# Attention on one core: PSUM banks dealt anew between transposed scores and the maxima ring

## The diff under test

`st`, `mx` and their seven banks become one PSUM tensor that is dealt in two ways. In the two attention passes the first three banks hold transposed scores, one head each in turn, and the other four are the ring. Each head's scores have their own semaphore step and their own exponential, of up to 512 columns instead of 1024. Code outside the loop keeps the old split into `st` and `mx`. As the ring now includes a bank that the first projections use, TensorE's wait for the end of these moves ahead of the first maxima units.

```diff
--- before.py
+++ after.py
@@ -44,7 +44,8 @@
 SLOTS = 3
 LEAD = 14
 PER = 4
-RING = 3
+RING = 4
+SINGLES = 3
 PROBS = 8
 E, HID = 8, 512
 HC = HID // P
@@ -94,8 +95,9 @@
 
         m = {}
 
-        m["st"] = ctx.enter_context(nc.psum_tensor("st", [P, 4 * CH], F32))
-        m["mx"] = ctx.enter_context(nc.psum_tensor("mx", [P, RING * CH], F32))
+        eight = ctx.enter_context(nc.psum_tensor("st", [P, 7 * CH], F32))
+        m["st"], m["mx"] = eight[:, 0:4 * CH], eight[:, 4 * CH:7 * CH]
+        m["scores"], m["ring"] = eight[:, 0:SINGLES * CH], eight[:, SINGLES * CH:7 * CH]
         m["po"] = ctx.enter_context(nc.psum_tensor("po", [P, CH], F32))
 
         m["ident"] = sb("ident", [P, P])
@@ -746,8 +748,8 @@
         return chunk_end[g][0] + 3
 
 
-    st = [m["st"][:, 2 * CH * s:2 * CH * (s + 1)].rearrange("p (j q) -> p j q", j=2) for s in range(2)]
-    banks = [m["mx"][:, CH * s:CH * (s + 1)] for s in range(RING)]
+    st = [m["scores"][:, CH * s:CH * (s + 1)] for s in range(SINGLES)]
+    banks = [m["ring"][:, CH * s:CH * (s + 1)] for s in range(RING)]
     po = m["po"]
     qs, ks, vst = m["qs"], m["ks"], m["vst"]
     probs = m["probs"]
@@ -984,6 +986,7 @@
         def _(pe):
 
             pe.wait_ge(projected["v_copied"], B * NCH)
+            pe.wait_ge(projected["rest1"], 2 * B * NCH)
 
         for v in range(LEAD):
             for n in range(PER * v, PER * v + PER):
@@ -995,11 +998,9 @@
         def _(pe):
             pe.sem_inc(pv_done, 4)
 
-            pe.wait_ge(projected["rest1"], 2 * B * NCH)
-
         @block.scalar
         def _(act):
-            act.sem_inc(exp_done, 2)
+            act.sem_inc(exp_done, SINGLES)
             act.sem_inc(o_out, 1)
 
             act.wait_ge(projected["stored"], B * BATCH_STORED)
@@ -1015,26 +1016,28 @@
 
                 pe.wait_ge(mrows_in[qc], M_IN * (g + 1))
 
-            pe.wait_ge(exp_done, 2 * s + pair + 1)
             diagonal = is_causal(g) and kb * P >= qc * CH
-            for jj in range(2):
-                j = 2 * pair + jj
+            for j in (2 * pair, 2 * pair + 1):
+                to = st[(HG * s + j) % SINGLES]
+
+                pe.wait_ge(exp_done, HG * s + j + 1)
                 for c in range(0, P, VW):
-                    mm = nc.tensor.matmul(st[pair][c:c + VW, jj, 0:w], ks[:, slot, j, kb * P + c:kb * P + c + VW],
+                    mm = nc.tensor.matmul(to[c:c + VW, 0:w], ks[:, slot, j, kb * P + c:kb * P + c + VW],
                                           qs[:, slot, qc, j, q0:CH], start=True, stop=not diagonal)
                 for c in range(0, P, VW) if diagonal else ():
-                    mm = nc.tensor.matmul(st[pair][c:c + VW, jj, 0:P], m["identb"][:, c:c + VW], m["mask_kq"][:],
+                    mm = nc.tensor.matmul(to[c:c + VW, 0:P], m["identb"][:, c:c + VW], m["mask_kq"][:],
                                           start=False, stop=True)
-            mm.then_inc(st_ready, 1)
+                mm.then_inc(st_ready, 1)
 
         @block.scalar
         def _(act):
-
-            act.wait_ge(st_ready, 2 * s + pair + 1)
             if pair == 0:
                 act.wait_ge(pv_done, s + 1)
-            nc.scalar.activation(probs[:, (2 * s + pair) % PROBS, :, 0:w], st[pair][:, :, 0:w],
-                                 ACT.Exp).then_inc(exp_done, 1)
+            for j in (2 * pair, 2 * pair + 1):
+
+                act.wait_ge(st_ready, HG * s + j + 1)
+                nc.scalar.activation(probs[:, (2 * s + pair) % PROBS, j % 2, 0:w], st[(HG * s + j) % SINGLES][:, 0:w],
+                                     ACT.Exp).then_inc(exp_done, 1)
 
     def values(s):
         g = pass_of[s]
@@ -1051,7 +1054,7 @@
 
                 pe.wait_ge(o_out, NCH * g + (qc + 1))
 
-            pe.wait_ge(exp_done, 2 * s + 4)
+            pe.wait_ge(exp_done, HG * s + HG + SINGLES)
             for j in range(HG):
                 mm = nc.tensor.matmul(po[VW * j:VW * j + VW, q0:CH], vst[:, slot, kb, j, :],
                                       probs[:, (2 * s + j // 2) % PROBS, j % 2, 0:w],
```

## The program it belongs to

```python
# first attention (causal)
q = query @ wq + query @ Aq @ Bq * LORA_SCALE
k = query @ wk
v = query @ wv + query @ Av @ Bv * LORA_SCALE
q, k, v = split(q), split(k), split(v)          # (2, 16, 1024, 8)
q, k = apply_rope(q, sin, cos), apply_rope(k, sin, cos)
scores = einsum('bhqd,bhkd->bhqk', q, k) / sqrt(dh)
scores = where(causal, -1e9, scores)
out = einsum('bhqk,bhkd->bhqd', softmax(scores), v)
x = layernorm(x + merge(out) @ wo)
# second attention: the same without rotation, low-rank updates and mask
# on layernorm(x); then x + attention, layernorm, eight experts, layernorm
```

## The kernel as it stood

| what | value |
|---|---|
| time, median of 3 runs | 835.63 us (835.62 to 836.09) |
| profiled execution: time, span | 836.05 us, 834.2 us |
| PE (TensorE matmuls) busy | 733.6 us, 88% |
| DVE (VectorE) busy | 645.1 us, 77% |
| ACT (ScalarE) busy | 471.1 us, 56% |
| POOL (GpSimd) busy | 191.0 us, 23% |

### Profiler output for the unedited kernel

The page is one execution under the profiler, slowest core; times in us unless marked ns, Lnnn a source line. Parts: engine busy times, 40 slices in busy tenths (PEclk is TensorE's granted clock), DMA queues, the critical chain, the costliest instruction groups (busy, mean ns, idle before and its releaser), DMA issues. The chain is left out here.

```text
span 834.2 us, 27306 instructions
## 1 busy us (share of the span) xinstructions
PE 733.6 (88%) x11870; PEld 369.9 (44%) x11871; DVE 645.1 (77%) x1363; ACT 471.1 (56%) x588; POOL 191.0 (23%) x337
## 2 busy tenths in 40 slices
PE   3819799999999999988999999999999999750995
PEld 2412355555545555433344444444444442440984
DVE  3839488888877889998899999999999990350564
ACT  1310266566555665656777777777777779510542
POOL 8221112112222121113211110011111111155586
PEclk9965699999999999999999999999999999955998
DMA  5242202112010420210022242020100000333220
GB/s 117 75 126 66 59 14 61 29 36 62 17 46 8 130 55 11 60 48 13 2 60 78 57 149 50 13 46 16 36 26 3 3 3 1 99 117 113 68 84 23
DMA packets 29493, 43.35 MB, mean 52 GB/s; under 512 B 6775, under 2 KB 22280, under 8 KB 28224
## 3 DMA queue, kind: packets, MB, share of 16 engines
q1 hardware_dynamic: 27168, 37.21, 16.4%
q0 software_dynamic: 1600, 3.36, 1.2%
q10 hardware_dynamic: 608, 1.07, 0.6%
HBM read 28.74 MB, written 12.93 MB: 50 GB/s over the span
## 5 line engine op out<-in xcount | busy, mean ns | idle before, releaser
L881 DVE TENSOR_REDUCE a_maxima<-mx 128x1 f32<-128x512 f32 (+3 forms) x896 | 513.1, 626 | 62.2 <-PE mx L871 38.1
L1036 ACT ACTIVATE a_probs<-st 128x1024 f32<-128x1024 f32 x448 | 395.5, 932 | 221.2 <-PE st L1023 110.4
L868 PE MATMUL mx<-ks,qs 96*32 96x512 bf16 (+3 forms) x3584 | 320.4, 372 | 35.5 <-DMA ks<-parts_k 16.8
L1023 PE MATMUL st<-qs,ks 128*32 128x512 bf16 (+3 forms) x3584 | 259.9, 359 | 1.2 <-ACT a_probs L1036 0.8
L1056 PE MATMUL po<-a_probs,vst 128*32 128x512 f32 (+3 forms) x1792 | 212.3, 549 | 0.6 <-ACT a_probs L1036 0.6
L868 PEld LDWEIGHTS mx<-ks,qs 96*32 96x32 bf16 x3584 | 96.9, 97 | 215.9 <-DVE a_maxima L881 100.2
L1023 PEld LDWEIGHTS st<-qs,ks 128*32 128x32 bf16 x3584 | 94.4, 97 | 71.1 <-ACT a_probs L1036 13.5
L841 POOL TENSOR_TENSOR a_mparts<-a_mrows,a_zeros 16x128 bf16<-16x128 f32 x32 | 14.3, 447 | 431.2 <-DVEq L921 431.2
L1056 PEld LDWEIGHTS po<-a_probs,vst 128*32 128x32 f32 x1792 | 53.4, 111 | 38.2 <-ACT a_probs L1036 1.5
L871 PE MATMUL mx<-mask_qk,identb 128*32 128x128 bf16 x1024 | 61.9, 239 | 0.0
L1026 PE MATMUL st<-mask_kq,identb 128*32 128x128 bf16 x1024 | 53.7, 222 | 0.0
(11 more groups left out here) (172 smaller groups left out, 524.1 us busy)
## 6 DMA issues: line engine op xcount, KB each, us to landing
qs<-parts_q SPq DMA_DIRECT2D x48, 192.0 KB
ks<-parts_k SPq DMA_DIRECT2D x48, 192.0 KB
w<-in_L_ffn_w SPq DMA_DIRECT2D x8, 512.0 KB, 7.7
slots<-no_token SPq DMA_DIRECT2D x1, 2955.5 KB, 12.4
moe_taken<-slots SPq DMA_DIRECT2D x23, 128.5 KB, 2.0
parts_q<-a_probs SPq DMA_DIRECT2D x6, 256.0 KB, 4.5
parts_k<-a_probs SPq DMA_DIRECT2D x6, 256.0 KB, 4.5
qs<-a_mparts SPq DMA_DIRECT2D x96, 4.0 KB, 1.8
```

Of the source, the lines that this page charges most:

```text
L868: mm = nc.tensor.matmul(bank(e)[c:c + VW, 0:w], qs[0:MROW, slot, qb // QPC, j, q:q + VW], ks[0:MROW, slot, j, ck * CH:ck * CH + w], start= ...
L881: nc.vector.tensor_reduce(maxima[:, slot, qb // QPC, QPC * j + qb % QPC, ck:ck + 1], bank(e)[:, 0:w], X, ALU.max).then_inc(*release(e))
L1023: mm = nc.tensor.matmul(st[pair][c:c + VW, jj, 0:w], ks[:, slot, j, kb * P + c:kb * P + c + VW], qs[:, slot, qc, j, q0:CH], start=True, st ...
L1036: nc.scalar.activation(probs[:, (2 * s + pair) % PROBS, :, 0:w], st[pair][:, :, 0:w], ACT.Exp).then_inc(exp_done, 1)
```

## Measured

Slower: a run takes 5.7% more time than it did.

The change made the kernel slower: 883.75 us (883.13 to 884.06) against 835.86 us for the kernel before in the same comparison, a ratio of 1.0568, 95% interval 1.055 to 1.0587. The profiled execution after took 883.86 us with a span of 882.0 us, 47.8 us more than the 834.2 us of before.

The account below looks back on a forecast made before the run. TensorE was taken to set the pace in the full passes. Added were 28 us (full steps), 17 us (causal) and 6 us (last steps), less 12 us for the ring: net +39 us, 874 us, range 855 to 898.

Parts of the forecast that it names:

- the full steps: 114 steps with maxima tiles in the full passes, each stalled 0.25 us on TensorE: 28 us more.
- the causal steps: 96 steps with narrower exponentials and extra mask matmuls, taken at 0.18 us each: 17 us more.
- The chain that sets the step: Head 3 waits for head 0's exponential: can start 1.08 us after head 0, due at 0.87, 0.21 us stall per step.
- the 0.04 us: Added to the stall of each full step on TensorE for weights that can't be loaded ahead: 0.04 us.
- The credit for the fourth ring bank: Part of the 78 us that weight loads wait for VectorE comes back, most lying under matmuls: 12 us less.
- The end without maxima units: Last 14 steps, bound by ScalarE at 4 x 0.60 instead of 1.94 us: 0.46 us each, 6 us more.
- The other side: Head 0's exponential released just in time, fourth bank removes real waits: about 823 us; chance of faster 0.07.

## Afterwards

### Why the prediction was right on the cause and the total, and where its terms were off

**The main cause.** The kernel became 47.8 us longer in the profiled span (834.2 to 882.0) because three single banks make the scores of head 3 wait for the exponential of head 0 of the same step. With three score banks against four, both with a ring of three, the span is 889.0 against 832.6 us: 56.4 us for that one bank, and the kernel with four took 834.8 us. With the three banks kept and only head 3 moved behind the values in TensorE's order, the kernel took 831.6 us, slightly less than the 836.1 us of the kernel before in the same comparison. With two banks, where heads 2 and 3 both wait, it took 975.2 us.

**The total.** Forecast were 39 us more, 874 us; measured were 47.9 us more, 883.75 us. With the ring kept at three banks the three score banks cost 889.0 - 834.2 = 54.8 us of span, where the terms for the full steps, the causal steps and the end made 28 + 17 + 6 = 51 us. The fourth ring bank gave back 7.0 us, where 12 us were credited.

**The chain that sets the step.** The prediction had head 3 released 1.08 us after head 0's start, 0.21 us too late, and added 0.04 us for a late weight load: 0.25 us of stall. The trace after shows the same chain a little longer. ScalarE starts 0.50 us after head 0 does (523.26 against 522.76), where 0.39 + 0.04 was summed; the exponential and the release take 0.65 us more, as summed; head 3's weights go out at 523.91, 1.15 us after head 0. They were due at 0.87 us, so 0.28 us is the whole stall, and no run shows the 0.04 us. One full step grew from 2.59 to 2.89 us, and 104 full steps grew by 29.3 / 104 = 0.28 us each on average. The term was 28 us for 114 steps; 104 of them cost 29.3 us, and the 8 between the attentions only 0.3 us. The mechanism was right and the start of ScalarE was sized 0.07 us too small; that the 0.04 us made up for part of it is luck.

Of those 0.07 us, 0.06 lie in a part of the change that the sum left out: the diff turns round the two waits ahead of a step's first exponential. In both kernels the wait written second is an instruction of its own in ScalarE's queue. Line, operation, count, ns and start, in the kernel before (502 to 506 us) and in the one after (523 to 524 us):

```profile
L1035 ACTq EVENT_SEMAPHORE  x1: 17/17/17, 503.9 to 503.9; - x1
```

```profile
L1038 ACTq EVENT_SEMAPHORE  x1: 17/17/17, 523.2 to 523.2; - x1
```

Before, that was the wait for the values (L1035), which was over at 503.9, long before the next scores began at 505.19, and the exponential itself waited for the scores: it started 0.44 us after the second head of its pair (median of the full passes from 424 to 685 us). After, the wait for the scores is the separate one (L1038): it runs 0.44 us after head 0's start, and the exponential starts at 0.50 us. With head 3 behind the values, head 3's exponential has that wait alone and again starts 0.44 us after its head. No run turns the two waits back alone, so what that would save is not shown.

The Trainium skill, Perfetto Trace Analysis, Optimization Strategy, says that a gap that repeats over a stretch, on the engine that should be saturated, can mean that PSUM or SBUF lacks room for the next tile. The trace agrees: the full steps are longer by 0.28 us on average, and one more score bank closes that gap.

**The causal passes.** Foreseen were 17 us, ahead of a credit of 12 us for the ring that was not split by stretch. The stretch grew by 14.4 us. With three score banks and a ring of three it grew by 276.0 - 256.3 = 19.7 us, so the three banks cost about 0.21 us in each of 92 steps, not 0.18, and the ring's fourth bank gave back 5.3 us.

**The credit for the fourth ring bank was too large.** It was set at 12 us out of 78 us of weight loads waiting for VectorE. Measured beside three score banks, it is 7.0 us of span, or 8.65 us by the median times. Part of what it could save was already gone: with three banks in the ring the stall at the scores alone cuts that wait from 78.0 to 35.5 us. In the full passes the fourth bank is worth 0.7 us in 104 steps, and without the stall it is worth nothing there either: 288.9 us with head 3 behind the values and a ring of four, 288.7 us with four score banks and a ring of three. From 424 to 685 us of the kernel before, weight loads wait 27.9 us for VectorE while TensorE's matmuls are busy for all 261.0 us, so these waits lie under running matmuls, as the prediction said of most of them.

**The end without maxima units was explained wrongly.** The prediction took 4 x 0.60 us of ScalarE for each of the last 14 steps, 6 us more in all. The last 16 steps did grow by 4.2 us, but with four single banks, and the same exponentials per head, they take 33.3 us against 33.5 before. So those 4.2 us are the bank wait again, and that the term came near is luck. One exponential of 512 columns is recorded with 606 ns on average, but one that follows another starts before that one has ended: four in a row take 2.06 us, so the last three add (2.06 - 0.60) / 3 = 0.49 us each.

The Trainium skill, ScalarE: Activation LUTs, What ACT_TABLE_LOAD costs, gives an instruction with immediate scale and bias 186 ns + 0.833 ns per column and says that instructions back to back overlap by about 93 ns. An estimate from it is 0.61 us for one head and 0.52 us for each that follows. The first agrees with the 606 ns; for the followers the trace shows 0.49 us, and the measurement decides.

**The other side.** The way to a faster kernel was said to be an exponential that is released just in time, with the fourth ring bank taking away real waits, at about 823 us. Once head 3 comes behind the values, nearly all of the stall in the full passes is gone (weight loads of the scores wait 6.1 us for ScalarE from 424 to 685 us, against 52.2 us), and that kernel took 831.6 us. So the first half held, and the bank's gain was sized too high here too: the full passes took 288.9 us in that kernel, 288.7 us in the kernel before, and the last 16 steps took 2.4 us longer.

### What to carry to other kernels

Count a buffer's turns in time, not in banks: for each bank, set the time from the end of its writing to its next writing in the producer's order against the consumer's start, duration and release. Where an in-order engine comes to the reuse early, moving the blocked piece behind other ready work costs no bank (831.6 against 883.8 us here). A bank is worth what its waits add to the engine that sets the pace: the ring's waits lay largely under running matmuls and its fourth bank gave 7 us, while the wait for a score bank stopped TensorE and the scores' fourth, at a ring of three, gave 56 us. Where an instruction has two waits, look in the trace for the one that it carries itself: 0.06 us lay behind the separate one here, in a chain that stalled for 0.28 us.

### What the runs showed of the hardware that was not expected

Splitting an exponential over 1024 columns into two over 512 costs ScalarE little when they follow each other: four heads take 2.06 us against 1.94 us for two pairs, 0.12 us per step, and with four banks none of it appears in the time. Where the wait for the scores stood as a semaphore instruction of its own ahead of the exponential, the exponential came later: 0.50 us from the start of a head's matmuls to its exponential, against 0.44 us where the exponential itself held that wait. In all five kernels with one exponential per head the first one of a step shows 0.50 us (medians from 424 to 685 us).
